# Audio tower with sparse-head attention: a separate program for the first batch's front, and a split ending of the last batch

## What was changed

Batch 0's front no longer goes through the calendar. Each engine runs a function `first_front` of its own ahead of the periods. In it the scores stay in two PSUM pairs, where VectorE takes the maximum and ScalarE the exponential, without the copy to `att_sc`; VectorE scales the layer-norm rows (also the first layer norm of batch 1), divides the attention output by the row sum and adds it to the residual in one operation, and makes the parts of k, while GpSimd makes those of q, each in two halves of the tokens. The parts of head 0 go to `stack` straight from SBUF. TensorE gets twelve matmuls of constants while the first layer norm runs. In the last batch heads 0 to 5 are normalised once their outputs are there, heads 6 and 7 by VectorE after the last step, and VectorE adds the projection from PSUM to the residual without ScalarE's copy; the last result is stored in three transfers, the first after its first half; warming matmuls are issued in the last periods too. Declarations of the new semaphores are left out of the diff.

```diff
 ALONE_MID = {4: 2, 6: 2, 8: 2, 10: 2, 12: 2, 14: 2, 16: 2, 18: 2, 20: 2, 22: 2, 24: 2, 26: 2, 28: 2, 30: 2, 32: 2, 34: 2, 36: 2, 38: 2, 40: 2, 42: 2}
+FILL_ROWS = 12
+TAIL_MID, TAIL_ROWS, TAIL_END = {48: 4}, {}, {46: 3, 48: 4, 50: 2, 52: 2}
 ALONE_ROWS = {4: 3, 8: 3, 12: 3, 16: 3, 20: 3, 24: 3, 28: 3, 32: 3, 36: 3, 40: 3, 44: 3}
...
-    if place(j) == 0 and (front or (b, j) == (batches - 2, STEPS - AHEAD)):
-        return front - 1 if front else batches - 1
+    if place(j) == 0 and (front is None and (b, j) == (batches - 2, STEPS - AHEAD) or front is not None and front > 1):
+        return batches - 1 if front is None else front - 1
     return None
 def calendar(batches):
-    out = [(-1, j, 0) for j in range(-AHEAD, STEPS - AHEAD, 2)]
-    out += [(-1, j, 1) for j in range(-AHEAD, 0, 2)]
+    out = [(-1, j, 1) for j in range(-AHEAD, 0, 2)]
     out += [(0, j, 1) for j in range(0, FIRST, 2)]
...
                 n = len(jobs)
-                bank = n % 4 if batch == 0 and b < 0 else slot
+                bank = slot
                 after = [number[NEEDS[name], batch]] if name in NEEDS else []
...
                 return pair[3][:, 0, 3 * P:4 * P]
-            if job.bank in ("F", "G"):
-                return pair[3][:, "FG".index(job.bank), :]
-            return pair[job.bank // 2][:, job.bank % 2, :]
+            return pair[3][:, "FG".index(job.bank), :]
...
+            def first_parts():
+                rows = ((0, 1, 2), (3, 4), (5,)), ((5, 3, 0), (4, 1), (2,))
+                for part in range(3):
+                    for w, ready in enumerate(((s_f_q1, s_f_q2, s_f_q3)[part], (s_f_k1, s_f_k2, s_f_k3)[part])):
+                        sp.wait_ge(ready, 2)
+                        for row in rows[w][part]:
+                            sp.dma_start(stack[D * row:D * (row + 1), 0, w, :], parts[0:D, w, part, :]
+                                         ).then_inc(s_stack_first, 16)
+                        sp.dma_start(qk_parts[0, w, part], parts[:, w, part, :]).then_inc(stored(w, part)[0], 16)
             def store_parts(fb):
-                for part, ready, before in ((0, s_p1, 4 * fb + 2), (1, s_p2, 2 * fb), (2, s_p3, 2 * fb)):
+                for part, ready, before in ((0, s_p1, 4 * fb - 2), (1, s_p2, 2 * fb - 2), (2, s_p3, 2 * fb - 2)):
                     for w in range(2):
                         sp.wait_ge(ready, before + w + 1)
                         sp.dma_start(qk_parts[fb, w, part], parts[:, w, part, :]).then_inc(stored(w, part)[0], 16)
@@ -407,7 +445,7 @@
                 def wait_stored(w, part):
-                    if h % HEADS == 0:
+                    if h % HEADS == 0 or (b, h) == (0, 1):
                         sem, each = stored(w, part)
...
+            def store_last_result():
+                sp.wait_ge(s_res, 2 * B - 1)
+                sp.dma_start(out[B - 1, 0:3 * P, :].rearrange("(t p) c -> p t c", p=P), res[:, 0:3, :]
+                             ).then_inc(s_out, 16)
+                sp.wait_ge(s_res, 2 * B)
+                sp.dma_start(out[B - 1, 3 * P:(NT - 1) * P, :].rearrange("(t p) c -> p t c", p=P), res[:, 3:NT - 1, :]
+                             ).then_inc(s_out, 16)
+                sp.dma_start(out[B - 1, (NT - 1) * P:N, :], res[0:LAST, NT - 1, :]).then_inc(s_out, 16)
             def store_result(b):
                 sp.wait_ge(s_res, 2 * b + 2)
                 sp.dma_start(out[b, 0:(NT - 1) * P, :].rearrange("(t p) c -> p t c", p=P), res[:, 0:NT - 1, :]
@@ -444,14 +491,13 @@
                     load_stack(b, HEADS + 2)
             sp.sem_inc(s_out, 16)
-            store_parts(0)
-            load_stack(0, 0)
+            first_parts()
             load_stack(0, 1)
             load_stack(0, 2)
             for b in range(B):
                 batch(b)
-            store_result(B - 1)
-            sp.wait_ge(s_out, 32 * B + 16)
+            store_last_result()
+            sp.wait_ge(s_out, 32 * B + 32)
             for w, part in ((0, 0), (1, 0), (1, 2)):
...
                         pool.wait_ge(s_lrs, done)
-                        for t in tiles:
+                        for t in tiles if ln or fb > 1 else ():
                             nc.gpsimd.tensor_scalar((xn, yn)[ln][:, t, :], (h1, h2)[ln][:, t, :], ln_mv[:, t, 0:1],
...
+            def first_deviations(ln, half):
+                done, some = 2 * ln + half + 1, slice(3 * half, 3 * half + 3)
+                pool.wait_ge(s_lmv, NT * ln + 3 * half + 3)
+                apart(nc.gpsimd.tensor_scalar(ln_ve[:, some], ln_mv[:, some, 1], EPS, None, ALU.add)
+                      ).then_inc(s_lve, 1)
+                pool.wait_ge(s_lve, done)
+                nc.gpsimd.tensor_tensor(ln_pow[:, some], ln_ve[:, some], neg_half[:, some], ALU.pow
+                                        ).then_inc(s_lpow, 1)
+                pool.wait_ge(s_lpow, done)
+                nc.gpsimd.tensor_tensor(ln_rstd[:, some], ln_pow[:, some], real[:, some], ALU.mult
+                                        ).then_inc(s_lrs, 1)
+            def first_q_parts(half):
+                tokens = slice(H2 * half, H2 * (half + 1))
+                pool.wait_ge(s_f_qf, half + 1)
+                nc.gpsimd.tensor_tensor(rem[:, 0, tokens], qf[:, 0, tokens], parts[:, 0, 0, tokens], ALU.subtract
+                                        ).then_inc(s_f_remq, 1)
+                pool.wait_ge(s_f_remq, half + 1)
+                nc.gpsimd.tensor_copy(parts[:, 0, 1, tokens], rem[:, 0, tokens]).then_inc(s_f_q2, 1)
+                pool.wait_ge(s_f_q2, half + 1)
+                nc.gpsimd.tensor_tensor(parts[:, 0, 2, tokens], rem[:, 0, tokens], parts[:, 0, 1, tokens], ALU.subtract
+                                        ).then_inc(s_f_q3, 1)
+            def first_residual():
+                pool.wait_ge(s_h2, NT)
+                nc.gpsimd.tensor_tensor(hT[:, 0, :].rearrange("p (t c) -> p t c", t=NT), h2[:],
+                                        wob_row[:].unsqueeze(1).broadcast_to([P, NT, P]), ALU.add
+                                        ).then_inc(s_resid, 1)
+            def first_front():
+                first_deviations(0, 0)
+                first_deviations(0, 1)
+                first_deviations(1, 0)
+                first_deviations(1, 1)
+                first_q_parts(0)
+                first_q_parts(1)
             def last_parts(w, fb):
-                pool.wait_ge(s_rem, 2 * fb + w + 1)
+                pool.wait_ge(s_rem, 2 * (fb - 1) + w + 1)
                 parts_free(pool, w, 1, fb)
                 nc.gpsimd.tensor_copy(parts[:, w, 1, 0:N], rem[:, w, :]).then_inc(s_p2, 1)
-                pool.wait_ge(s_p2, 2 * fb + w + 1)
+                pool.wait_ge(s_p2, 2 * (fb - 1) + w + 1)
                 parts_free(pool, w, 2, fb)
                 nc.gpsimd.tensor_tensor(parts[:, w, 2, 0:N], rem[:, w, :], parts[:, w, 1, 0:N], ALU.subtract
                                         ).then_inc(s_p3, 1)
             def values(fb):
-                copied(pool, "v1", fb)
+                if fb:
+                    copied(pool, "v1", fb)
+                else:
+                    pool.wait_ge(s_f_vrows, 2)
                 nc.gpsimd.tensor_tensor(v_aug[:, :, 0:HEADS * DA].rearrange("p t (h d) -> p t h d", d=DA)[:, :, :, 0:D],
                                         v_rows[:].rearrange("p t (h d) -> p t h d", d=D),
                                         vb_row[:].rearrange("p (h d) -> p h d", d=D).unsqueeze(1).broadcast_to(
@@ -590,17 +678,19 @@
                     last_parts(0, front)
                 if front is not None:
                     front_ops(place(j), front)
-                if b >= 0 and j == (54 if b == B - 1 else 56):
+                if b < 0 and j == -2:
+                    first_residual()
+                if b >= 0 and j == (48 if b == B - 1 else 56):
+                    heads = slice(0, 6 if b == B - 1 else HEADS)
                     pool.wait_ge(s_oinv, b + 1)
-                    nc.gpsimd.tensor_tensor(o_n[:].rearrange("p t h d -> p h t d"), o_raw[:, :, :, 0:D],
-                                            o_inv[:].rearrange("p (h t) -> p h t", t=NT).unsqueeze(3).broadcast_to(
-                                                [P, HEADS, NT, D]), ALU.mult).then_inc(s_on, 1)
+                    nc.gpsimd.tensor_tensor(o_n[:, :, heads, :].rearrange("p t h d -> p h t d"), o_raw[:, heads, :, 0:D],
+                                            o_inv[:].rearrange("p (h t) -> p h t", t=NT)[:, heads, :].unsqueeze(3
+                                            ).broadcast_to([P, heads.stop, NT, D]), ALU.mult).then_inc(s_on, 1)
                 if b > 0 and j == 46:
                     result(b - 1)
-                if b == B - 1 and j == 58:
-                    result(b)
+            first_front()
             periods(period)
...
-            def warm(b, j, front, with_front, alone):
-                if b < 0 or j >= TPB and b == B - 1:
+            def warm(b, j, front, with_front, alone, tail):
```

(285 more changed lines are left out.)

2 lines of the change are left out of this document (1 added, 1 removed).

## What the kernel has to compute

```python
# tokeniser: context of 5, linear 640 -> 128, relu, batch norm over all batches and tokens
h = relu(einsum('btf,of->bto', concat_of_5_shifts(x), W) + b)
h = gamma * (h - mean_bt(h)) * rsqrt(var_bt(h) + 1e-5) + beta

# full attention over 746 tokens, one head of 128 (keys and queries from the layer norm)
xn = layernorm(h)
h = h + softmax(((xn @ Wq + bq) * 128**-0.5) @ (xn @ Wk + bk).T) @ xn

# second block on y = layernorm(h)
y = layernorm(h)
y = y + depthwise_conv3(y) + pos_b
q, k, v = split(y @ qkv_w.T + qkv_b)          # 8 heads of 16
logits = (q * 128**-0.5) @ k.T                # per head, 746 x 746
idx = top_k(logits, 16)                       # per query row
out = softmax(logits[idx]) @ v[idx]
h = h + out @ wo_w.T + wo_b
```

## Where the time went without the edit

| what | value |
|---|---|
| median of 3 runs | 1290.01 us (1289.21 to 1291.59) |
| profiled execution, its own time | 1290.31 us |
| span of the profiled execution | 1288.6 us |
| busy PE / DVE / ACT / POOL | 89% / 86% / 77% / 26% |
| mean granted TensorE clock, whole span | 0.979 |
| granted clock in 80 to 100, 100 to 120, 120 to 140, 140 to 160 us | 0.76, 1.00, 0.83, 0.57 |
| granted clock in 1260 to 1275 and 1275 to 1289 us | 0.89, 0.71 |
| DVE busy in 60 to 160 us, and in 180 to 200 us | 20.35 of 100 us, 19.96 of 20 us |

### Profiler output for the unedited kernel

One profiled execution on the slowest core, in us unless ns is written; L12 is line 12 of the kernel. 1 busy time (PEld: TensorE's weight loads), 2 busy tenths in 40 slices (PEclk: granted clock), 3 DMA queues, 4 the chain that ended last, 5 costly groups with the idle time before them and its releaser, 6 DMA issues. The chain is left out here.

```text
span 1288.6 us, 35691 instructions
## 1 busy us (share of the span) xinstructions
PE 1150.5 (89%) x13425; PEld 859.3 (67%) x13425; DVE 1108.9 (86%) x1854; ACT 994.1 (77%) x2061; POOL 338.4 (26%) x742
## 2 busy tenths in 40 slices
PE   7956599989999999999999999999999999888895
PEld 4635366767677766777677767766677767666664
DVE  1112299999999999999999999999999999999993
ACT  2135388888889888888888888988888888866774
POOL 1023412251214412351225221441235122311001
PEclk9979699999999999999999999999999999989998
DMA  3100100010001100010001100110001000110000
GB/s 85 37 0 1 55 11 20 21 56 20 17 15 57 32 21 20 25 49 27 20 20 57 32 17 14 57 32 20 21 23 50 27 20 20 57 32 18 19 15 25
DMA packets 36769, 37.58 MB, mean 29 GB/s; under 512 B 5048, under 2 KB 36472, under 8 KB 36600
## 3 DMA queue, kind: packets, MB, share of 16 engines
q1 hardware_dynamic: 36600, 35.31, 8.7%
HBM read 22.80 MB, written 12.49 MB: 27 GB/s over the span
## 5 line engine op out<-in xcount | busy, mean ns | idle before, releaser
L610 PE MATMUL pair<-stack 98*128 98x128 bf16 (+1 forms) x3072 | 464.5, 247 | 28.9 <-ACT pen L938 24.6
L938 ACT ACTIVATE pen<-pair,top_b 128x746 bf16<-128x746 f32 x384 | 340.1, 886 | 126.1 <-DVE top_b L1079 116.9
L610 PEld LDWEIGHTS pair<-stack 98*128 98x128 bf16 (+1 forms) x3072 | 271.4, 98 | 223.2 <-ACT pen L938 92.8
L1066 DVE MAX8 top_a<-pair 128x8 f32<-128x746 f32 x384 | 357.2, 930 | 20.4 <-PE pair L610 20.1
L1079 DVE MAX8 top_b<-rest 128x8 f32<-128x746 f32 x384 | 356.6, 929 | 10.4 <-issue 1.0
L929 ACT ACTIVATE wT<-pair 128x384 f32<-128x384 f32 x768 | 335.9, 496 | 36.0 <-PE pair L610 35.2
L1072 DVE MATCH_REPLACE8 rest<-top_a,pair 128x746 f32<-128x746 f32 x384 | 355.0, 924 | 0.3 <-issue 0.3
L610 PE MATMUL pair<-neg_big,pen 128*128 128x128 bf16 x2304 | 309.4, 220 | 0.0
L610 PEld LDWEIGHTS pair<-neg_big,pen 128*128 128x128 bf16 x2304 | 225.7, 98 | 2.5
L583 POOL CAST shift<-top_a 128x2 bf16<-128x2 f32 x192 | 37.3, 194 | 649.9 <-DVE top_a L1066 509.1
L610 PE MATMUL pair<-W_cols,wo_cols 128*128 128x128 f32 x984 | 156.6, 288 | 7.7 <-ACT qf L904 3.7
(11 more groups left out here) (116 smaller groups left out, 1224.4 us busy)
## 6 DMA issues: line engine op xcount, KB each, us to landing
qk_parts<-parts SPq DMA_DIRECT2D x48, 192.0 KB, 2.0
stack<-qk_parts SPq DMA_DIRECT2D x128, 72.0 KB
stack<-qk_parts SPq DMA_DIRECT2D x128, 48.0 KB
stack<-qk_parts SPq DMA_DIRECT2D x128, 24.0 KB
x_sb<-in_x_dram SPq DMA_DIRECT2D x8, 375.0 KB
out_dram<-res SPq DMA_DIRECT2D x8, 320.0 KB
out_dram<-res SPq DMA_DIRECT2D x8, 53.0 KB
W_rows<-in_L_tok_W_dram SPq DMA_DIRECT2D x1, 320.0 KB, 2.9
```

The lines of the kernel that those rows point to most:

```text
L610: return nc.tensor.matmul(o, lhsT=l, rhs=r, start=start, stop=stop, skip_group_check=True)
L938: nc.scalar.activation(halves(pen[:, s, 0:N]), pair[s][:, :, 0:H2], ACT.Relu, bias=top_b[:, s, 7:8], scale=-1.0).then_inc(s_pen, 1)
L1066: apart(nc.vector.max(top_a[:, s, :], pair[s][:, :, 0:H2])).then_inc(s_ta, 1)
```

## Measured

The kernel now needs 2.6% less time.

The median went from 1290.8 us (4 runs) to 1257.3 us (4 runs, 1255.6 to 1257.9), a ratio of 0.9739 with a 95% interval of 0.9722 to 0.9756. That is 33.5 us by the medians. The profiled execution took 1257.85 us, its span is 1256.1 us against 1288.6 before.

The account below looks back on a forecast made before the run. The prediction held the front bound by one serial chain across the engines until the first MAX8 at 155.81 us, then VectorE's steps setting the pace; 1290.0 - 25 (front) - 4 (ending) = 1261 us, with 1254 to 1270 holding 8 times in 10.

Parts of the forecast that it names:

- First layer norm: Front, first layer norm: scaling moves from GpSimd to VectorE, so the attention's first maximum starts near 86.5, not 92.82: 6 us.
- Attention tiles and second layer norm: Front: without score copy and GpSimd's addition TensorE limits tiles, 3.4 us not 4.77: 8 us; second layer norm scaled on VectorE: 2 us.
- Second layer norm to first step: Front, transposes to first MAX8: 28 us, mostly GpSimd cutting parts then scaling batch 1's rows; halves on two engines leave 18: 10 us.
- it doesn't become shorter still because eighteen transfers must be issued: Front, before the first step: eighteen transfers for head 0, at about 0.6 us each, keep the stretch at about 18 us.
- The ending: After the last step: less normalisation, cheaper additions without a ScalarE copy, and a better clock, together 4 us.
- two terms for the normalisation and the additions: Ending: most of GpSimd's 1.49 us normalisation goes, and about 2 us of 1.94 us for additions plus a ScalarE copy.
- clock term: Ending: a better clock after the last step, 0.71 granted before, may return 1 us more.
- The loop between is untouched: Steps between front and ending: no change in their time was forecast.
- The rival of the forecast: Loop: each of 192 periods 0.17 us longer through late buffer or lower clock, costing 33 us, giving 1294; chance of slower 0.02.

## Afterwards

### Why the prediction was right, and which terms were mis-sized

The main cause of the measured outcome is the first batch's front. From the batch norm to the first MAX8 it took 81.1 us and takes 57.2, and since VectorE is busy for 1081 of the 1108 us of steps that follow, the 23.9 us come off the end. The forecast had 25 us or so for it, from terms that add up to 26. The second cause is the ending, 6.8 us. With the new ending alone on the old kernel the ending shrank by 6.7 us and the time was 1282.5 us.

- **First layer norm, forecast 6 us, measured 5.1.** VectorE scales three tiles in 0.86 us, GpSimd took 2.36. Of the 5.1 us, 1.4 hang on the twelve matmuls of constants: without them and those of the ending the first maximum came 14.4 us after the batch norm in place of 13.0, and the granted clock between 79 and 84 us was 0.50, where with them it was 1.00 between 81 and 86 us. The forecast put no share on these matmuls.
- **Attention tiles and second layer norm, forecast 8 and 2 us, measured 7.5 and 2.0.** A tile went from 4.77 us to 3.19 in the mean, and TensorE became the limit as argued, but for idle times of 0.3 to 0.8 us in three places. The five intervals between the products of the six tiles give 7.5 us, and the way from the last products to the transposes of the second layer norm 2.0. With the copy of the scores put back a tile took 4.26 us and the front 7.1 us more, so the copy is the larger part; the other 0.5 us of a tile are left for the operations that went with it, which no run put back.
- **Second layer norm to first step, forecast 10 us, measured 9.3, and the main reason for it holds.** The forecast laid the 28 us on GpSimd, which cuts the parts of q and k one after another and then scales batch 1's rows. With both given back to GpSimd the front grew by 6.2 us and the time was 1263.0 us. But the halves on two engines did not bring head 0's operand forward, as the forecast's account suggests: its last transfer was issued 53.9 us after the batch norm with all the cutting on GpSimd and 53.4 with the halves. What came forward are batch 1's rows, because GpSimd was free 4.1 us sooner for the deviations that the scaling needs, and because VectorE scaled the rows. By the traces before and after, 5.8 of the 9.3 us lie between the last cutting and those rows:

```profile
136.92 1.60 POOL L542 TENSOR_TENSOR rem<-qf,parts 128x746 f32<-128x746 f32 x1 [7.61 <-ACT qf L904]
...
150.46 2.36 POOL L524 TENSOR_SCALAR xn<-h,ln_mv,ln_rstd 128x128 f32<-128x128 f32 x3
```

  Before, GpSimd began to cut at 136.92 and the rows were there at 152.82; after the change it cuts the second half from 119.34 and they are there at 129.44. The other 3.4 us came in the convolution and the projections, ahead of the cutting. The matmuls of the convolution's second half, first the two rows of before and then the one of after:

```profile
129.14 2.24 PE L610 MATMUL pair<-yT,taps 128*128 128x187 f32 x6 [0.58 <-ACT yT L894]
...
132.41 1.95 PE L610 MATMUL pair<-yT,taps 128*128 128x186 f32 x6
```

```profile
114.62 2.17 PE L700 MATMUL pair<-yT,taps 128*128 128x187 f32 x12 [0.58 <-ACT yT L1095]
```

  The granted clock was 0.53 between 127 and 132 us before and is 1.00 between 113 and 118 us now. Which part of the 3.4 us is the clock and which the new order was not separated.
- **The step that missed in this stretch: "it doesn't become shorter still because eighteen transfers must be issued".** The forecast took the transfers that fill head 0's operand for the limit. They were not. TensorE waited 2.43 us for batch 1's scaled rows, and one of those scalings took 1.93 us in place of 0.34, because GpSimd added the output bias at the same time. With that addition moved to a later period the first step came 1.0 to 1.3 us earlier, and only then did a wait for a transfer appear, of 0.40 us. With head 0's operand sent by way of DRAM besides, the first step came 1.2 us later than that. So the size of the term hardly suffered: the transfers are the next limit, 1.0 to 1.3 us behind.
- **The ending, forecast 4 us, measured 6.8.** The two terms for the normalisation and the additions were about right: together 3.3 us by the traces (1.4 and 1.95), against about 3 forecast. The clock term was sized at 1 us and is 2.3: without the added matmuls the last 48 products took 2.77 us again in place of 1.52, at a granted clock of 0.54 in place of 1.00, so mostly at the lower of the two levels (1.2 GHz) in place of the upper (2.4 GHz), and the ending 20.0 us in place of 17.6. The store was not in the sum. It ends 0.85 us sooner after the last addition, now that half of the result is stored ahead; no run has the three stores taken out alone. By the Trainium skill, page "TensorE: Matmul & The Clock Gate", section "Part 1: The HAM clock gate", "the default state is throttled, and activity releases the throttle"; the trace agrees, with 1.52 us for the same 48 products when matmuls of constants fill the waits ahead of them and 2.77 us when they don't.
- **"The loop between is untouched" missed by 2.4 us, to the good side.** The two profiled kernels with the old front have steps of 1108.4 and 1108.6 us. Of the six with the new front five have 1105.7 to 1106.4, and the one whose head 0 goes by way of DRAM 1107.6, with an added wait of 1.0 us for a transfer in it. The difference sits in a few periods. Six times in the old kernel, and at the same six steps in the old kernel with the new ending, VectorE stands for 0.2 to 0.4 us ahead of an instruction with nothing to wait for; after the change the profile shows that once, and in the kernel with the cutting and batch 1's scaling on GpSimd, whose steps take 1105.8 us, not at all. That is 1.7 of the 2.4 us (2.1 us of such gaps in the old kernel, 0.46 in the new). One such place, before and then after, in the same step:

```profile
643.22 0.94 DVE L1079 MAX8 top_b<-rest 128x8 f32<-128x746 f32 x1 [0.35 <-issue]
```

```profile
618.94 0.17 DVE L1297 BATCH_NORM_AGGREGATE ln_mv<-ln_stats 128x2 f32<-128x6 f32 x1
619.11 0.94 DVE L1358 MAX8 top_b<-rest 128x8 f32<-128x746 f32 x1
```

The gaps are tied to places in the program, since they recur to 0.02 us in another kernel with the same front, and they moved when VectorE's stream got other instructions in front. What they are was not tested, and the cause of the 2.4 us stays open beyond this count. The Trainium skill, page "Runtime: NRT & Kernel Launch", section "Instruction fetch mechanics", says that each engine's instructions are streamed in blocks while it runs and that crossing a block is mostly hidden; no run here shows whether these gaps are such crossings.

The rival of the forecast, a longer period through a late buffer or a lower clock, did not happen: the most frequent period is 5.55 us in both.

### What to carry to other kernels

When a long stage is bound by one engine without a break, look at how late that engine starts: here it stood nearly idle for the first 155 us, and a copy or a slow engine on the serial chain ahead of it shows in the end time: the copy of the scores cost 7.1 us of the front. The fronts of the other seven batches keep that copy, in a stage where VectorE is busy for 98% of the time; what it costs there was not tested. Write the prologue as a program of its own, with the data left where it is made and the elementwise work on whichever engine is idle there, instead of running it through the schedule that was made to fill gaps. When a chain has been shortened, read the bracket of the last wait in the new timeline before trusting the old explanation of what limits it, since the next limit may be only a microsecond behind.

### What the runs showed of the hardware

- GpSimd held VectorE up where neither waits on a semaphore. A scaling of 128x128 f32 took 0.34 us alone and once 1.93 us beside GpSimd's addition of 1.80 us, which took no longer than in two other kernels (1.81 and 1.84 us). A cast of 128x373 from f32 to bf16 took 0.36 us with GpSimd idle and 0.95 us or 1.72 us with GpSimd subtracting. The kernel after the change has four such casts of 0.93 to 0.95 us. The rows in the first fence below are of the kernel after the change, those in the second of the kernel with the cutting on GpSimd:

```profile
114.39 0.95 DVE L1444 CAST parts<-qf 128x373 bf16<-128x373 f32 x1
...
127.00 2.44 DVE L1303 TENSOR_SCALAR xn<-h,ln_mv,ln_rstd 128x128 f32<-128x128 f32 x3 [0.86 <-POOL ln_rstd L566]
127.04 1.80 POOL L618 TENSOR_TENSOR hT<-h,wob_row 128x768 f32<-128x768 f32 x1
```

```profile
113.06 0.36 DVE L1441 CAST parts<-qf 128x373 bf16<-128x373 f32 x1
...
118.07 1.60 POOL L607 TENSOR_TENSOR rem<-qf,parts 128x746 f32<-128x746 f32 x1 [7.00 <-ACT qf L1113]
...
118.16 1.72 DVE L1441 CAST parts<-qf 128x373 bf16<-128x373 f32 x1
```

  By the Trainium skill, page "SBUF — State Buffer", section "Who interferes with whom", VectorE's copies, casts and scalar operations in a two-port mode contend with GpSimd, and the one that comes second is blocked for the whole instruction of the first. The trace agrees on the blocking: the cast of 1.72 us begins 0.09 us after GpSimd's subtraction and ends 0.21 us after it, and the scaling of 1.93 us, the first of the three at 127.00, ends 0.09 us after GpSimd's addition. On the order it agrees for the cast; the scaling's record begins 0.04 us before that of the addition, and yet the scaling is the one held up.
- Matmuls of constants ahead of the last real ones were worth 2.3 us of the ending and cost nothing that the trace shows: the wait of the last products for their operand ends 3.2 us after the start of ScalarE's last penalty operation (`pen`) with them and without them.
- Issuing a small transfer from SBUF to SBUF kept SyncE's sequencer for 0.5 to 0.6 us, about the same as the 0.6 us of a load from DRAM, so that with twelve direct transfers and six stores the first step came only 1.2 us sooner than with six stores and six loads back from DRAM. The eighteen of the kernel after the change were issued in 11.0 us, from 118.83 to 129.80.
